# Scores and weights on sixteen 32x32 tiles of TensorE, behind the sums, with VectorE's masks ahead of e

**Trace summary.** One profiled execution on the slowest core, in us unless ns is written; L12 is line 12 of the kernel. 1 busy time (PEld: TensorE's weight loads), 2 busy tenths in 40 slices (PEclk: granted clock), 3 DMA queues, 4 the chain that ended last, 5 costly groups with the idle time before them and its releaser, 6 DMA issues.

```text
span 194.8 us, 8437 instructions; the slowest of 8 cores (190.6 to 194.8 us)
## 1 busy us (share of the span) xinstructions
PE 177.8 (91%) x3611; PEld 151.3 (78%) x3611; DVE 135.5 (70%) x417; ACT 104.3 (54%) x260; POOL 35.1 (18%) x71
## 2 busy tenths in 40 slices
PE   7969999999999897999999999999999999699950
PEld 2557888888898785789998878888888877399940
DVE  2665667897868989854796479746686897844553
ACT  3352575776666564675434634855236365369610
POOL 1032112144133330101022221211220102200110
PEclk9996999999999999999999999999999999999998
DMA  5870323144000000000000000000000000000011
GB/s 110 139 263 32 103 90 107 61 116 123 7 3 3 3 3 5 0 3 5 0 5 3 3 3 27 3 5 7 3 0 3 5 30 0 0 5 0 0 33 31
DMA packets 4839, 6.55 MB, mean 34 GB/s; under 512 B 576, under 2 KB 2752, under 8 KB 4800
## 3 DMA queue, kind: packets, MB, share of 16 engines
q1 hardware_dynamic: 4800, 5.98, 11.1%
HBM read 5.45 MB, written 0.52 MB: 31 GB/s over the span
## 4 chain that ended last, share of the span: by engine, by line
PE 70%; DVE 11%; ACT 5%; issue 5%; DMA 4%; SPq 1%; POOL 1%; POOLq 0%; DVEq 0%; ACTq 0%
PE ps L302 10%; PE ps L348 9%; PE ps L303 9%; PE ps L408 7%; PE ps L396 7%; PE ps L335 5%; PE ps L301 5%; DMA kkv<-w_qk 4%; PE ps L456 4%; PE ps L376 3%; PE ps L367 2%; PE ps L480 2%; PE ps L352 1%; PE ps L383 1%; PE ps L319 1%
## 5 line engine op out<-in xcount | busy, mean ns | idle before, releaser
L802 DVE TENSOR_TENSOR pm<-ps,table 128x512 f32<-128x512 f32 x32 | 22.1, 689 | 4.4 <-PE ps L408 3.5
L853 POOL TENSOR_TENSOR root<-ve,minus_half 128x2 f32<-128x2 f32 (+1 forms) x18 | 12.2, 678 | 66.0 <-DVE ve L699 43.4
L809 DVE TENSOR_TENSOR wt<-ps,table 128x512 f32<-128x512 f32 x32 | 21.8, 681 | 0.0
L348 PE MATMUL ps<-pm,kkv 128*32 128x128 f32 x512 | 21.1, 283 | 0.4 <-DVE pm L802 0.4
L874 POOL TENSOR_TENSOR kkv<-kkv,table 128x256 f32<-128x256 f32 x16 | 10.4, 653 | 51.1 <-ACT kkv L554 49.6
L617 ACT ACTIVATE pds<-ps 128x320 f32<-128x320 f32 (+1 forms) x32 | 13.5, 422 | 10.7 <-PE ps L352 6.6
L792 DVE TENSOR_TENSOR pds<-pds,table 128x128 f32<-128x128 f32 x32 | 9.5, 296 | 13.8 <-ACT pds L617 13.2
L554 ACT ACTIVATE kkv<-ps 128x512 f32<-128x512 f32 x16 | 9.6, 598 | 15.4 <-PE ps L303 15.4
L348 PEld LDWEIGHTS ps<-pm,kkv 128*32 128x32 f32 x512 | 12.3, 110 | 6.8 <-issue 6.0
L396 PE MATMUL ps<-qs,kt 32*128 32x128 f32 x256 | 16.9, 326 | 0.0
L302 PE MATMUL ps<-gel_lo,wh_hi 128*128 128x256 f32 x64 | 15.5, 286 | 0.5 <-DVE xt_lo L732 0.5
(11 more groups left out here) (124 smaller groups left out, 510.6 us busy)
## 6 DMA issues: line engine op xcount, KB each, us to landing
kkv<-w_qk SPq DMA_DIRECT2D x2, 256.0 KB, 6.0
kkv<-w_kv SPq DMA_DIRECT2D x2, 256.0 KB, 7.3
gel<-w SPq DMA_DIRECT2D x2, 256.0 KB, 9.0
pre<-h SPq DMA_DIRECT2D x2, 256.0 KB, 2.9
oe<-h SPq DMA_DIRECT2D x2, 256.0 KB, 3.1
x<-h SPq DMA_DIRECT2D x2, 256.0 KB, 2.8
out<-outt SPq DMA_DIRECT2D x4, 128.0 KB, 2.7
table<-tables SPq DMA_DIRECT2D x1, 384.0 KB, 9.5
```

What stands on the lines that cost most here:

```text
L348: m = mm(x_v[rows(h), cols(part)], kkv[:, b, g, cu, part, rows(h)], pm[:, n % 2, h, :], start=(c == 0 and part == 0), stop=True, skip_grou ...
L802: tt(pm[:, n % 2], a_v, lower, ALU.mult).then_inc(s_m, 1)
L809: tt(wt[:, n % 2], w_v, lower, ALU.mult).then_inc(s_wt, 1)
L853: tt(root[:, i, cs], ve[:, i, cs], minus_half[:, cs], ALU.pow).then_inc(s_root[name], 1)
```

**Starting point.**

| | before |
|---|---|
| median of 3 runs | 196.4 us |
| the profiled execution | 196.71 us |
| its span on the slowest core | 194.8 us (cores 190.6 to 194.8) |
| TensorE matmul (PE) busy | 177.8 us, 91%, 3611 instructions |
| TensorE weight load (PEld) busy | 151.3 us, 78% |
| VectorE (DVE) busy | 135.5 us, 70% |
| ScalarE (ACT) busy | 104.3 us, 54% |
| scores, L396 | 256 instructions, 16.9 us |
| weights, L408 | 512 instructions in two groups, 13.4 and 13.2 us |
| P and D, L348 | 512 instructions, 21.1 us |

**Task.**

```python
def step(carry, qkv):
    S_K, C_QV, G = carry
    q_t, k_t, v_t = qkv
    C_prev = GAMMA * C_QV
    k_C = jnp.einsum('bhk,bhkv->bhv', k_t, C_prev)
    G = GAMMA * G + k_t[..., :, None] * k_C[..., None, :]
    S_K = GAMMA * S_K + k_t[..., :, None] * k_t[..., None, :]
    C_QV = C_prev + q_t[..., :, None] * v_t[..., None, :]
    S_C = jnp.einsum('bhij,bhjv->bhiv', S_K, C_QV)
    o_t = jnp.einsum('bhk,bhkv->bhv', q_t, S_C - G)
    return ((S_K, C_QV, G), o_t)
...
x = x + _layernorm(attention(_layernorm(x)))       # x: 16 x 512 x 128
x = x + _layernorm(ffn(_layernorm(x)))             # ternary weights, 128 -> 512 -> 512 -> 512 -> 128
```

**Modification.** The scores of a head, one matmul with 128 stationary columns on 32 rows, become four with 32 columns each, so that the four heads and the four blocks of columns make sixteen tiles; so do the two halves of the weights. TensorE's order in a slot becomes turns, sums, scores, weights, P and D, outputs, fills. ScalarE copies the turned q and D ahead of P and D, and VectorE masks scores and weights ahead of making e.

```diff
+            def tokens(cu, b):
+                return slice(cu * P + b * DK, cu * P + (b + 1) * DK)
...
-                for h in range(4):
-                    m = mm(a_v[:, h, :], kt[rows(h), u % 2, g, cols(cu)], qs[rows(h), u % 2, g, cols(cu)], start=True, stop=True)
+                for b in range(4):
+                    for h in range(4):
+                        m = mm(a_v[rows(b), h, :], kt[rows(h), u % 2, g, tokens(cu, b)], qs[rows(h), u % 2, g, cols(cu)],
+                               start=True, stop=True, skip_group_check=True)
                 m.then_inc(s_a, 1)
...
-                q = qs[:, u % 2, g, cols(cu)]
-                for part in range(2):
-                    for h in range(4):
-                        at_rest, moving = (q, pds[:, n % 8, 0:P]) if part == 0 else (pds[:, n % 8, P:2 * P], q)
-                        m = mm(w_v[:, h, :], at_rest[rows(h), :], moving[rows(h), :], start=(part == 0), stop=(part == 1),
-                               skip_group_check=True)
+                q, e, d = qs[:, u % 2, g, cols(cu)], pds[:, n % 8, 0:P], pds[:, n % 8, P:2 * P]
+                for at_rest, moving in ((q, e), (d, q)):
+                    for b in range(4):
+                        for h in range(4):
+                            m = mm(w_v[rows(b), h, :], at_rest[rows(h), rows(b)], moving[rows(h), :], start=(at_rest is q), stop=(at_rest is d),
+                                   skip_group_check=True)
                 m.then_inc(s_w, 1)
...
+                    if i0:
+                        scores(*i0)
+                    if i2:
+                        weights(*i2, i0)
                     if i1:
                         pd(*i1)
                     if i3:
                         outputs(*i3)
-                    if i0:
-                        scores(*i0)
-                    if i2:
-                        weights(*i2, i0)
...
+                if i2 and i2[4] < NC - 1:
+                    n = i2[0]
+                    k = update_number(n)
+                    act.wait_ge(s_t, k + 1)
+                    if n >= 1:
+                        act.wait_ge(s_o, n)
+                    fn(qdn[:, k % 2], ot_v[:, 0:2 * P], ACT.Copy).then_inc(s_tc, 1)
                 if i1:
...
                     fn(pds[:, n % 8, 0:w], x_v[:, 0:w], ACT.Copy).then_inc(s_pdc, 1)
-                if i2 and i2[4] < NC - 1:
-                    n = i2[0]
-                    k = update_number(n)
-                    act.wait_ge(s_t, k + 1)
-                    if n >= 1:
-                        act.wait_ge(s_o, n)
-                    fn(qdn[:, k % 2], ot_v[:, 0:2 * P], ACT.Copy).then_inc(s_tc, 1)
...
-                if i1:
-                    n, u, j, g, c, cu = i1
-                    p_part, d_part = pds[:, n % 8, 0:P], pds[:, n % 8, P:2 * P]
-                    dve.wait_ge(s_pdc, n + 1)
-                    tt(p_part, p_part, gain[:, c * P:(c + 1) * P], ALU.mult).then_inc(s_pg, 1)
-                    dve.wait_ge(s_pg, n + 1)
-                    tt(p_part, p_part, d_part, ALU.subtract).then_inc(s_e, 1)
                 if i0:
...
                     tt(wt[:, n % 2], w_v, lower, ALU.mult).then_inc(s_wt, 1)
+                if i1:
+                    n, u, j, g, c, cu = i1
+                    p_part, d_part = pds[:, n % 8, 0:P], pds[:, n % 8, P:2 * P]
+                    dve.wait_ge(s_pdc, n + 1)
+                    tt(p_part, p_part, gain[:, c * P:(c + 1) * P], ALU.mult).then_inc(s_pg, 1)
+                    dve.wait_ge(s_pg, n + 1)
+                    tt(p_part, p_part, d_part, ALU.subtract).then_inc(s_e, 1)
```

**Predicted.** The prediction took TensorE to bound the kernel mid-program: 196.4 us, less 2.6 for fewer changes of tiling, plus 0.5 for waits in slots with short fills, gives 194.3 us, range 191.8 to 201.

**After the run.** Change in run time: +22.7%.

The changed kernel takes 241.98 us (median of 4 runs, 240.22 to 242.47). The kernel before, with a fourth run added, has a median of 196.8 us: a ratio of 1.227, 95% interval 1.220 to 1.234. It is 45 us slower. Two executions of later kernels, 223.92 us of the new order alone (granted clock of TensorE 0.81 to 0.85 on cores 4 to 7) and 213.27 us of the kernel with eight tiles, count as slow ones and are left out of medians and ratios.

A forecast was written before the change was run, and what follows sets the result against it.

The forecast's parts named there:

- TensorE sets the pace; the change takes no streaming away.: Mid-program: TensorE is busy 91% of the span, its weight loads 78%; the change leaves streaming as it was.
- If sixteen tiles work side by side, 32 scores and 64 weights stream as long as 8 and 16 before.: Scores and weights of a slot: sixteen 32x32 tiles were assumed to stream as long as four 32x128 tiles, 0.88 us.
- The strongest way to a slower kernel: 15 ns a pair, 0.56 us more a slot, about 212 us.: Scores and weights, 32 slots: 96 instructions at 15 ns take 1.44 us, not 0.88; chance 0.28 for slower by over 1%.
- A change of tiling less saves 0.1 us in 26 slots, 2.6 us.: TensorE's slots with sums: three changes of tiling instead of four, about 0.1 us each in some 26 slots, 2.6 us less.
- The later copy of P and D and the later e cost 0.5 us.: Slots with short fills wait for ScalarE's later copy of P and D and VectorE's later e: 0.5 us in all.

**Why the prediction was wrong.**

The prediction was 194.3 us (191.8 to 201); measured were 241.98 us.

**The main cause** is the number of instructions that TensorE gets: four times as many for the same work. Sixteen tiles need four times as many loads and matmuls for the same streaming: 96 pairs a slot instead of 24, 4,608 instructions more. With the tiles alone put into the kernel before, it took 235.8 us; with the new order alone, 202.7 us. Of the 45 us, 39 are the tiles' and 6 the order's. The tiles cost in two ways. First, the pairs (a load and its matmul) pass too slowly: scores and weights of a slot take 1.41 to 1.48 us instead of 0.88, about 18 us over 32 slots. Second, TensorE's program arrives too slowly: it comes in blocks of 256 instructions, and TensorE pauses for the next: once 4.2 us, while data kept the DMA engines 69% busy, and otherwise 0.9 to 2.3 us. Its pauses of over 0.8 us grew from 5.7 to 28.8 us, 24.8 of them waits for the program.

That the pauses are waits for the program, and not for data, is read off four things. For 15 of the 18 pauses the profile names no releaser, and these 15 end 1.3 to 1.5 us after a block lands. Of the other three, two are put down to other engines, and one stands before a layer norm. The pauses stand at the same instruction counts, some 252 apart or a multiple of it, in the changed kernel and in the one that has the tiles alone (13 of the latter's 14), though the order of their work differs. And twenty more matmuls of 0.11 us in each of 24 slots, in both kernels, shrank the gap between the two from 45 to 29 us. That the data traffic made the 4.2 us pause so long is likely and not shown: in the kernel with the tiles alone the pause at the same instruction count was 1.5 us, though its block landed amid the same late weights. The Trainium skill has the mechanism in "Runtime: NRT & Kernel Launch", section "Instruction fetch mechanics": the program is refilled in 16 KiB blocks of 256 instructions, fetched while the present block runs. The block size agrees with this trace (18 blocks more for 4,608 instructions more); that the cost is "mostly hidden" holds for the kernel before, none of whose pauses of over 0.8 us is such a wait, and not for this one.

**"TensorE sets the pace; the change takes no streaming away."** Right for the kernel before, and no streaming went away. In the changed kernel the first half holds in part: TensorE was idle 37.8 us, and when half the streaming of scores and weights was left out, some 10 us less of work brought only 3.

**"If sixteen tiles work side by side, 32 scores and 64 weights stream as long as 8 and 16 before."** This is the step that failed: the sum of the forecast put both the issue of four times as many instructions and their delivery at nothing. That sixteen tiles can work side by side is true: the 32 scores of a slot without sums start within 233 ns, 6.7 ns apart but for one pause, as long as the 8 scores on four tiles take. It does not last. The weights behind them start a pair every 16.7 ns and take 1.10 us instead of 0.56, and scores that follow the sums without a pause start over 0.45 us. With the new tiles and half the tokens streamed, the 96 pairs still took 1.09 us, 11.4 ns each, where half of the old 0.88 us would be 0.44. The prediction took its case from eight matmuls side by side in the sums. The Trainium skill, "TensorE: Matmul & The Clock Gate", section "Part 3: Packing small matmuls — row/col tiling", puts about 4 ns between the starts of matmuls on different tiles; the 6.7 ns here are of that order, the 16.7 ns are not.

**"The strongest way to a slower kernel: 15 ns a pair, 0.56 us more a slot, about 212 us."** For the pace the term came out: 1.41 to 1.48 us against the 1.44 us that it gave. Part of that is luck, as it took 15 ns for a price of the instruction alone, and with half the streaming it was 11.4 ns. It had too small a chance (0.28), and its 212 us were too low, since it priced the instructions and not their delivery, and counted 0.5 us for the order instead of 6. That delivery had a price was to be seen nowhere in the kernel before, where pauses without a releaser were small; what was there to be read was the queue of the program, 31 blocks in 195 us. The change asked for 49.

**"A change of tiling less saves 0.1 us in 26 slots, 2.6 us."** The 0.1 us were read in the wrong place. They are the time from scores to weights (0.32 us) less that of eight later instructions (0.23), but scores and weights had the same 32x128 tiles, so no change of tiling lies between them, and on 32x32 tiles the weights come 0.31 us behind the scores as well. The saving exists where sums and scores join: the scores start 0.04 us behind the last sums, where 0.20 us passed at a change of tiling. Of these 0.16 us, 0.07 are lost again, as scores and weights behind sums take 1.48 us and not 1.41. What is left, 0.09 us in a slot, is near the 0.1 by luck, and it drowns. No run measured it alone.

**"The later copy of P and D and the later e cost 0.5 us."** The mechanism was right in part, the term twelve times too small: with the new order alone the kernel lost 6 us, all in the first 70 us, where slots have short fills. There the turns wait for the copy of P and D (seven waits, 2.0 us), and TensorE twice waits for a block of its program (1.5 us); the rest is open. The prediction took the average slot; the price is set by the shortest ones.

What stays open is what sets the 16.7 ns between starts: how fast TensorE issues, how fast its instructions arrive, or tiles on the same rows that do not stream fully side by side. That the streaming has a part is measured (15 ns a pair with 128 tokens, 11.4 with 64) and not explained. So the number of instructions is shown as the cause of the pauses, and for the pace as a part of it only. The granted clock of TensorE was 0.88, 0.87 and 0.91 of the full 2.4 GHz in the stretches of 20 us from 40 to 100 us, which hold time at the lower level of 1.2 GHz, behind pauses of up to 4.2 us; in the kernel before it was 1.00 there. Of the 25.0 us of added busy time it can hold what the pace (18) and the order (3.9) leave, 3 us or so, as an estimate.

**What to carry to other kernels.**

Tiling a matmul finer leaves the streaming as it is and multiplies loads and matmuls; what it must fit under is the instruction rate, both in the densest stretch (here 15 ns for each pair of load and matmul, and 11 with half the columns) and over the kernel (here pauses at blocks of 256 instructions). Before packing more tiles, count instructions for each us of TensorE time, look at the program's DMA queue, and ask whether other transfers run at that time; with 48 pairs a slot (eight tiles) the stretch took 0.92 us instead of 0.88 and the kernel still lost 9 us against four tiles in the same order. And an order of work is to be judged in its shortest slots: what hides behind a long fill does not hide behind a short one.

**What the runs showed of the hardware.**

- Sixteen 32x32 tiles of float32 pass 32 scores, 128 columns each, as fast as four 32x128 tiles pass 8: the starts lie within 233 ns in both, if a pause of 0.20 us stands ahead of them.
- The pace of 6.7 ns between starts does not last: the weights behind such scores start every 16.7 ns, and scores only 0.04 us behind other small matmuls need 0.45 us for 32.
- TensorE's program comes in blocks of 256 instructions by a DMA queue (18 blocks more for 4,608 instructions more). With the DMA engines 69% busy with data, one pause for the next block lasted 4.2 us; with hardly anything else moving, such pauses were 0.9 to 2.3 us. Work went on 1.3 to 1.5 us after the block had landed.
- Between the sums (32x32 tiles) and what follows, a change of tiling left 0.20 us from start to start, no change 0.04 us.
- Where the fetch sets the time, shorter matmuls gain little: with half the tokens in scores and weights TensorE was busy 9.1 us less and idle 6.5 us more.
